# Work on all nodes moved from the gates' stage into the stage of the edge messages, through two stored tables

## The edit

`NodesAhead` takes the place of `Measure`. In the stage of the edge messages it measures the node rows, normalises them on ScalarE, turns them on TensorE, multiplies them with the upper half of `w_z`, and stores the turned rows and the products in two tables in DRAM. The stage of the gates loads both tables in place of the node rows. It no longer normalises or turns, has one product for `z` in place of two, and adds the stored part on VectorE ahead of the sigmoid. Some delays grow by one group, `psC` has two buffers in place of one, and the candidate's product comes one group later.

```diff
+class NodesAhead:
...
+        self.W = ph.sb("node_wz", [P, D])
+        self.x, self.stats = ph.sb("node_x", [P, R, 2 * T, D]), ph.sb("node_stats", [P, 2, 2 * T, 6])
+        self.mv, self.root, self.minus = (ph.sb(n, [P, 2, 2 * T] + w) for n, w in (
+            ("node_mv", [2]), ("node_root", []), ("node_minus", [])))
+        self.hT, self.z = ph.sb("node_hT", [P, 2, GW]), ph.sb("node_z", [P, 2, GW])
+        self.psU, self.psG = ph.ps("psU", [P, GW]), ph.ps("psG", [P, GW])
...
     def load(self, sp, g, s, back):
         if back == R:
-            sp.wait_ge(self.counted, g - R + 1)
+            sp.wait_ge(self.turned, 2 * (g - R + 1))
         for half in range(2):
             rows = self.x[:, s, half * T:(half + 1) * T, :].rearrange("p j d -> p (j d)")
             sp.dma_start(rows, table_rows(self.table, g * 2 + half)).then_inc(self.loaded[s], 16)
 
+    def store(self, sp, g, s, k, back):
+        columns = bass.ds(g * (2 * GW), 2 * GW)
+        sp.wait_ge(self.hT_ready, 2 * (g + 1))
+        sp.dma_start(self.rows_turned[:, columns], self.hT[:, :, :].rearrange("p h c -> p (h c)")).then_inc(self.hT_kept, 16)
+        sp.wait_ge(self.z_ready, 2 * (g + 1))
+        sp.dma_start(self.gate_part[:, columns], self.z[:, :, :].rearrange("p h c -> p (h c)")).then_inc(self.z_kept, 16)
+
     def vector_parts(self, nc, dve, passed):
         def count(g, s, k, back):
             dve.wait_ge(self.loaded[s], (k + 1) * 32)
-            if back == R:
-                dve.wait_ge(self.measured, g - R + 1)
             for j in range(2 * T):
-                i = nc.vector.bn_stats(self.stats[:, s, j, :], self.x[:, s, j, :])
+                i = nc.vector.bn_stats(self.stats[:, s % 2, j, :], self.x[:, s, j, :])
             i.then_inc(self.counted, 1)
 
         def measure(g, s, k, back):
+            if back >= 2:
+                dve.wait_ge(self.factors, g - 1)
             wait_apart(dve, self.counted, g + 1, passed)
...
-        def keep(g, s, k, back):
-            at = bass.ds(g * (2 * T), 2 * T)
-            dve.wait_ge(self.measured, g + 1)
...
+        def invert(g, s, k, back):
             dve.wait_ge(self.rooted, g + 1)
-            nc.vector.tensor_copy(self.sh.mean[:, at], self.mv[:, s, :, 0]).then_inc(self.kept, 1)
-            nc.vector.reciprocal(self.sh.scale[:, at], self.root[:, s, :]).then_inc(self.kept, 1)
...
-    def take_root(self, nc, act):
+            nc.vector.reciprocal(self.root[:, s % 2, :], self.root[:, s % 2, :]).then_inc(self.inverted, 1)
...
+        def centre(g, s, k, back):
+            dve.wait_ge(self.inverted, g + 1)
+            if back >= 2:
+                dve.wait_ge(self.normed, g - 1)
+            nc.vector.scalar_tensor_tensor(self.minus[:, s % 2, :], self.mv[:, s % 2, :, 0], -1.0, self.root[:, s % 2, :],
+                                           ALU.mult, ALU.mult).then_inc(self.factors, 1)
+        return count, measure, invert, centre
...
+    def scalar_parts(self, nc, act, passed):
...
-def message_edges(nc, sh, so, tag, table, w1, b1, w2, b2):
+
+        def normalise(g, s, k, back):
+            act.wait_ge(self.factors, g + 1)
+            for j in range(2 * T):
+                i = nc.scalar.activation(self.x[:, s, j, :], self.x[:, s, j, :], ACT.Relu, scale=self.root[:, s % 2, j:j + 1],
+                                         bias=self.minus[:, s % 2, j:j + 1])
+            i.then_inc(self.normed, 1)
+
+        def keep_turned(half):
+            def keep(g, s, k, back):
+                act.wait_ge(self.turned, 2 * g + half + 1)
+                if back:
+                    wait_apart(act, self.hT_kept, 16 * g, passed)
+                    act.wait_ge(self.product, 2 * (g - 1) + half + 1)
+                nc.scalar.activation(self.hT[:, half, :], self.psU[:, :], ACT.Copy).then_inc(self.hT_ready, 1)
+            return keep
+
+        def keep_product(half):
+            def keep(g, s, k, back):
+                act.wait_ge(self.product, 2 * g + half + 1)
+                if back:
+                    act.wait_ge(self.z_kept, 16 * g)
+                nc.scalar.activation(self.z[:, half, :], self.psG[:, :], ACT.Copy).then_inc(self.z_ready, 1)
+            return keep
+        return take_root, normalise, keep_turned(0), keep_turned(1), keep_product(0), keep_product(1)
+
+    def tensor_parts(self, pe):
+        def turn(half):
+            def turn(g, s, k, back):
+                if half == 0:
+                    pe.wait_ge(self.normed, g + 1)
+                    if back:
+                        pe.wait_ge(self.hT_ready, 2 * g)
+                else:
+                    pe.wait_ge(self.hT_ready, 2 * g + 1)
+                for j in range(T):
+                    i = pe.transpose(self.psU[:, j * P:(j + 1) * P], self.x[:, s, half * T + j, :], self.sh.ident[:, :])
+                i.then_inc(self.turned, 1)
+            return turn
+
+        def multiply(half):
+            def multiply(g, s, k, back):
+                pe.wait_ge(self.hT_ready, 2 * g + half + 1)
+                if half == 1 or back:
+                    pe.wait_ge(self.z_ready, 2 * g + half)
+                pe.matmul(self.psG[:, :], self.W[:, :], self.hT[:, half, :], start=True, stop=True).then_inc(self.product, 1)
+            return multiply
+        return turn(0), turn(1), multiply(0), multiply(1)
+
+
+def message_edges(nc, sh, so, tag, table, w1, b1, w2, b2, wz, rows_turned, gate_part):
...
-        every = Measure(ph, sh, table)
...
-                every.load(sp, g, s, back)
-            over_groups(sp, EG, (load, 0))
+                nodes.load(sp, g, s, back)
+
+            def store_nodes(g, s, k, back):
+                nodes.store(sp, g, s, k, back)
+            over_groups(sp, EG, (load, 0), (store_nodes, 4))
+            sp.wait_ge(nodes.hT_kept, 16 * EG)
+            sp.wait_ge(nodes.z_kept, 16 * EG)
...
-            count_all, measure_all, keep_all = every.vector_parts(nc, dve, passed)
-            over_groups(dve, EG, (messages, 3), (count, 0), (measure, 0), (owners, 2), (count_all, 0), (invert, 0), (norm_rows, 0),
-                        (measure_all, 0), (keep_all, 1))
-            dve.wait_ge(every.kept, 2 * EG)
+            count_nodes, measure_nodes, invert_nodes, centre_nodes = nodes.vector_parts(nc, dve, passed)
+            over_groups(dve, EG, (messages, 3), (count, 0), (measure, 0), (invert_nodes, 1), (owners, 2), (centre_nodes, 1),
+                        (count_nodes, 0), (invert, 0), (norm_rows, 0), (measure_nodes, 0))
...
-            over_groups(pe, EG, (turn, 1), (second_layer, 2), (add_up, 3), (first_layer, 1))
+            turn0, turn1, multiply0, multiply1 = nodes.tensor_parts(pe)
+            over_groups(pe, EG, (turn, 1), (turn0, 2), (second_layer, 2), (multiply0, 2), (add_up, 3), (turn1, 2), (first_layer, 1),
+                        (multiply1, 2))
...
-            over_groups(act, EG, (every.take_root(nc, act), 1), (hide, 2), (transposed, 1), (take_root, 0), (store, 4))
-
-
-def gated_nodes(nc, sh, so, tag, table, wz, wr, wh, bz, br, bh, out, wT, a_source):
+            root_nodes, normalise_nodes, turned0, turned1, product0, product1 = nodes.scalar_parts(nc, act, passed)
+            over_groups(act, EG, (root_nodes, 1), (hide, 2), (turned0, 2), (transposed, 1), (take_root, 0), (product0, 2),
+                        (store, 4), (turned1, 2), (normalise_nodes, 1), (product1, 2))
...
-        x, res, hT, new = (ph.sb(n, [P, H, T * D]) for n in ("x", "res", "hT", "new"))
-        xn, aT, z, r, t, above = (ph.sb(n, [P, 2, GW]) for n in ("xn", "aT", "z", "r", "t", "above_mean"))
+        res, new = (ph.sb(n, [P, H, T * D]) for n in ("res", "new"))
+        hT, z_part = ph.sb("hT", [P, R, GW]), ph.sb("z_part", [P, H, GW])
+        aT, z, r, t, above = (ph.sb(n, [P, 2, GW]) for n in ("aT", "z", "r", "t", "above_mean"))
         weighted = ph.sb("weighted", [P, T, D])
-        psH, psA, psZ, psR, psC, psO, psU = (ph.ps(n, [P, GW]) for n in ("psH", "psA", "psZ", "psR", "psC", "psO", "psU"))
+        psA, psZ, psR, psO, psU = (ph.ps(n, [P, GW]) for n in ("psA", "psZ", "psR", "psO", "psU"))
+        psC = ph.ps("psC", [P, 2, GW])
...
             def load(g, s, k, back):
                 spread.load(sp, g, s % H, min(back, H))
+                if back == R:
+                    sp.wait_ge(mixing, (g - R + 1) * 3)
+                sp.dma_start(hT[:, s, :], rows_turned[:, bass.ds(g * GW, GW)]).then_inc(hT_in[s], 16)
                 if back >= H:
-                    sp.wait_ge(normed, g - H + 1)
-                sp.dma_start(x[:, s % H, :], table_rows(table, g)).then_inc(loaded[s % H], 16)
+                    sp.wait_ge(z_summed, g - H + 1)
+                sp.dma_start(z_part[:, s % H, :], gate_part[:, bass.ds(g * GW, GW)]).then_inc(part_in[s % H], 16)
 
             def load_res(g, s, k, back):
                 if back >= H:
                     sp.wait_ge(added, g - H + 1)
```

(113 more changed lines are left out.)

16 lines of the change are left out of this document (7 added, 9 removed).

## The computation

```python
h = jnp.maximum(_layernorm(x, axis=-1), 0.0)
msg_input = jnp.concatenate([h[src], h[dst], edge_feats], axis=-1)
messages = jax.nn.relu(msg_input @ W_msg1 + b_msg1) @ W_msg2 + b_msg2
agg = jax.ops.segment_sum(messages, dst, num_segments=n)
hx = jnp.concatenate([h, agg], axis=-1)
z = jax.nn.sigmoid(hx @ W_z + b_z)
r = jax.nn.sigmoid(hx @ W_r + b_r)
h_tilde = jnp.tanh(jnp.concatenate([r * h, agg], axis=-1) @ W_h + b_h)
x = x + (1.0 - z) * h + z * h_tilde
```

## The kernel as it stood

| | |
|---|---|
| time, median of 3 runs | 4506.94 us (4504.23 to 4508.85) |
| the profiled execution: time, span | 4506.82 us, 4504.2 us |
| share of the span busy: PE, DVE, ACT, POOL | 77%, 73%, 43%, 60% |
| matmuls of the edge messages (psM, L1620) start, first to last | 2436.5 to 2921.3 us |
| matmuls of the update gate (psZ, L1853) start, first to last | 2945.0 to 3673.8 us |
| mean of one ACT copy of 128x512 out of PSUM (L1880) | 587 ns |
| `edges_all_x<-x`, 256 KB, from issue to landing | 3.0 us |

### One profiled run, no edit

The page is one execution under the profiler, slowest core; times in us unless marked ns, Lnnn a source line. Parts: engine busy times, 40 slices in busy tenths (PEclk is TensorE's granted clock), DMA queues, the critical chain, the costliest instruction groups (busy, mean ns, idle before and its releaser), DMA issues. The chain is left out here.

```text
span 4504.2 us, 81739 instructions
## 1 busy us (share of the span) xinstructions
PE 3464.8 (77%) x16704; PEld 2398.3 (53%) x16704; DVE 3286.3 (73%) x12234; ACT 1923.5 (43%) x4228; POOL 2684.7 (60%) x3536
## 2 busy tenths in 40 slices
PE   4665466999767999956796888899999968854443
PEld 2332234888434999933584555555555545544443
DVE  8776675888433888857676888779999988864443
ACT  5776234888333333323331333356666656620000
POOL 0566574222575655577556777567777767636666
PEclk9898798999898999989997888899999989986666
DMA  0332122555222555522495333243444421123333
GB/s 14 97 92 64 44 51 71 164 164 164 69 52 72 187 191 189 185 57 51 158 339 173 109 105 104 74 122 121 122 122 122 122 84 51 48 46 54 54 52 35
DMA packets 370965, 472.27 MB, mean 105 GB/s; under 512 B 114270, under 2 KB 194568, under 8 KB 370774
## 3 DMA queue, kind: packets, MB, share of 16 engines
q1 hardware_dynamic: 242296, 277.66, 21.0%
q0 software_dynamic: 72128, 90.82, 9.7%
q10 hardware_dynamic: 56448, 102.79, 6.4%
HBM read 353.44 MB, written 117.58 MB: 105 GB/s over the span
## 5 line engine op out<-in xcount | busy, mean ns | idle before, releaser
L1026 POOL COPY nodes_cut<-sums_by_node 128x128 f32 x1568 | 481.4, 348 | 484.0 <-PE nodes_psK L1037 399.5
L936 PE MATMUL edges_psS<-edges_own,edges_x 128*128 128x512 f32 (+3 forms) x1176 | 404.5, 494 | 290.1 <-issue 123.9
L936 PEld LDWEIGHTS edges_psS<-edges_own,edges_x 128*128 128x128 f32 x1176 | 236.6, 211 | 549.5 <-issue 444.1
L1539 POOL DMA_INDIRECT edges_x<-x,edges_ends x392 | 373.9, 954 | 135.0 <-issue 119.2
L2191 POOL DMA_INDIRECT out<-attend_sum_sums,attend_sum_to x196 | 309.3, 1578 | 187.9 <-DMA out<-attend_sum_sums,attend_sum_to 114.0
L258 PE MATMUL attend_sum_psS<-attend_sum_msg,attend_sum_eq 128*128 128x128 f32 x980 | 210.7, 406 | 267.7 <-DVE attend_sum_msg L2156 267.7
L1250 PE MATMUL nodes_psP<-nodes_weights,nodes_hT 128*128 128x256 f32 x1568 | 373.5, 381 | 0.0
L258 PEld LDWEIGHTS attend_sum_psS<-attend_sum_msg,attend_sum_eq 128*128 128x128 f32 x980 | 198.8, 312 | 280.0 <-DVE attend_sum_msg L2156 215.2
L714 POOL DMA_INDIRECT sorted_records<-spread_records,spread_to x196 | 191.9, 979 | 239.6 <-DVE spread_to L647 184.1
L1051 PE MATMUL nodes_psP<-nodes_sum_rows,nodes_place 128*128 128x128 f32 x2352 | 331.7, 284 | 0.0
L1046 ACT ACTIVATE nodes_sum_rows<-nodes_psK 128x512 f32<-128x512 f32 x392 | 232.9, 594 | 193.0 <-PE nodes_psK L1037 190.5
(11 more groups left out here) (288 smaller groups left out, 9307.0 us busy)
## 6 DMA issues: line engine op xcount, KB each, us to landing
nodes_rank_row<-rank_rows SPq DMA_DIRECT2D x392, 128.0 KB
x<-nodes_new ACTq DMA_DIRECT2D x196, 256.0 KB, 4.4
nodes_x<-x SPq DMA_DIRECT2D x196, 256.0 KB, 4.3
h<-nodes_h ACTq DMA_DIRECT2D x98, 256.0 KB, 2.8
nodes_x<-h SPq DMA_DIRECT2D x98, 256.0 KB
edges_all_x<-x SPq DMA_DIRECT2D x98, 256.0 KB, 3.0
nodes_res<-x SPq DMA_DIRECT2D x98, 256.0 KB, 4.2
out<-nodes_new ACTq DMA_DIRECT2D x98, 256.0 KB, 4.6
```

What stands on the lines that cost most here:

```text
L936: i = pe.matmul(psS[:, s % 2, 0:w], x[:, s, j, :], own[:, s % 2, j, 0:w], start=j == T - 1, stop=j == 0)
L1026: i = nc.gpsimd.tensor_copy(self.cut[:, s % 2, j * P:(j + 1) * P], self.so.sums[:, bass.ds(at, P)])
L1539: pool.indirect_dma_start(x[:, s, j, :], None, table, at).then_inc(gathered[s], 16)
```

## Expected

The prediction took VectorE to bound the gates' stage (about 50 us less) and GpSimd's gathers to set the edge stage's rhythm (about 35 us more with the moved work), ending some 15 us earlier: 4492 us, range 4435 to 4555 us.

## Timing with the edit

New time over old: 1.0329, so slower.

| | before | after |
|---|---|---|
| time, median | 4506.73 us (4504.23 to 4508.85) | 4657.4 us (4656.81 to 4659.66) |
| span of the profiled execution | 4504.2 us | 4655.1 us |
| edge stage: psM matmuls, first to last start (of their weight loads) | 2436.5 to 2921.3 us | 2439.2 to 2924.7 us |
| gates' stage: psZ matmuls, first to last start (of their weight loads) | 2945.0 to 3673.8 us | 2950.5 to 3814.9 us |
| gates' stage per group, that stretch over 97 | 7.51 us | 8.91 us |

The ratio after to before is 1.0329, 95% interval 1.0315 to 1.0344: slower by 3.3%. The edge stage took in all the moved work and kept its length (484.8 and 485.5 us). The gates' stage, from which work was taken, grew by 136 us between its first and last psZ matmul (864.4 for 728.8 us). Of the rest, 5.5 us lie ahead of the first psZ matmul and 9.8 us behind the last.

A forecast was written before the change was run, and what follows sets the result against it.

The forecast's parts named there:

- the gathers set the rhythm of the edge stage: Edge stage: eight GpSimd gathers of 0.95 us and the issue gaps before them make a group's 9.9 us.
- the edge stage takes in the moved work for about 35 us: Edge stage: with the moved work a group takes 10.6 us in place of 9.9, about 35 us more.
- the wait for the stores: Edge stage: ScalarE, about 8 us in a single-buffered chain, waits for two 512 KB stores to land.
- the condition: Edge stage: TensorE's work fits in 9.9 us only if the granted clock rises from 0.84.
- VectorE's work sets the rhythm of the gates, at about 7.1 us per group: Gates' stage: VectorE, without idle time, sets near 7.1 us per group in place of about 7.6, about 50 us less.
- the 0.42 us that VectorE was to gain: Gates' stage, per group: VectorE loses 1.10 us of normalising, gains an addition like the one of 0.68 us.
- The strongest way to the other side: Edge stage: clock stays 0.84 or store waits close an 11.5 us loop; costs 80 us, gates return 40; about 4547 us.
- the 0.35 given to "slower": Whole kernel: chance 0.35 that the change makes it slower by over 0.2%.
- the gates' stage would lose TensorE's and VectorE's work: Gates' stage, 98 groups: TensorE loses a 0.86 us product and four transposes, VectorE 1.10 us of normalising; about 50 us less.

## Review

### Why the prediction was wrong

The measured outcome is 4657.4 us for 4506.7, slower by 150.7 us. 4492 us was predicted. Of the 150.7 us, 136 lie in the stage of the gates between the first and the last product for z. **The main cause is two closed loops in the stage of the gates, made by the new schedule and not by the moved work.** One goes through the order of the parts on VectorE, where the product of r and h now stands second in a step in place of fifth, so that three more parts (statistics, the addition for z, the weighing) stand between it and the centring. Its turn, read with the other loop opened, was 8.15 us. The other goes through z: the mixing that reads it comes one group later while z keeps two buffers, so that the addition for z waits for a mixing of the same step. This was the longer one: in the changed kernel one turn in the timeline took 9.36 us, and a group 8.91 us in the mean. With the product of r and h and the addition for z moved back behind statistics and weighing, which takes the weighing out of both loops, the kernel took 4595.4 us, with a third buffer for z alone 4574.8 us, with both 4412.2 us. Each loop alone holds the stage (8.28 us per group with the order mended, 8.02 with the third buffer, 6.40 with both), so either edit gives only 62 or 83 us, and both give 245. With all delays of the gates' stage put back and two buffers it took 4568.0 us, as with the third buffer. The mixing was not put back by itself; that its delay is the one that closes the loop through z follows from the addition's wait in the code and from the third buffer, which changes nothing but that wait. In the kernel before, the product moved to second place, with nothing else changed, cost 211 us (4721.4 for 4510.1 us). That the moved work, the tables and the addition are not the cause is shown by the kernel with both edits, which has them all and is 97.8 us faster than the one before. Nor is the clock: the kernel before with the product moved had 1.00 in its gates' stage, between 3200 and 3400 us, and so had the one with the third buffer, between 3100 and 3600 us.

Point by point:

- That the gathers set the rhythm of the edge stage: right. 80 gathers in 100 us before and after.
- That the edge stage takes in the moved work for about 35 us: wrong in size, it cost under 1 us (485.5 for 484.8 us from its first to its last message product). The term that was mis-sized is the wait for the stores. ScalarE waited 17.5 us in all for the turned rows to be stored and 8.1 us for the products, between 2450 and 2900 us, and these waits fitted into the 9.9 us of the gathers. TensorE's work fitted as the granted clock rose from a mean of 0.84 to 1.00, which the prediction had named as the condition. It had been busy 86% before and was then busy 98%. The Trainium skill, "TensorE: Matmul & The Clock Gate", Part 1, says that the gate's ratio follows how busy the engine has recently been; these two rows agree. The busy share of a long stretch does not tell the clock by itself, though: in the gates' stage with a third buffer for z TensorE was busy 80 to 81% between 3100 and 3600 us and had 1.00.
- That VectorE's work sets the rhythm of the gates, at about 7.1 us per group: this is the step that failed. It took the sum of an engine's work for the length of a group, and looked at neither the order of the parts nor the number of buffers, though both stood in the diff. The stage came to 8.91 us per group with VectorE busy 56%, about 5 us of each group. The term was also too large as a sum of work: even with both edits VectorE was busy 87% of 6.40 us, about 5.6 us, and what set the 6.40 us was again a loop, the one through the order, at 6.41 us, with TensorE busy 98%. (A slip in the sum by itself: the 0.42 us that VectorE was to gain make 41 us over 98 groups, where about 50 were taken.)
- The strongest way to the other side was told as a loop of ScalarE through the stores in the edge stage, or a clock that stays at 0.84 there. A loop there was, but in the other stage and through other engines, so the 0.35 given to "slower" was not for what happened.
- That the gates' stage would lose TensorE's and VectorE's work was right: the kernel with both edits is 97.8 us faster than the one before, and its products for z, first to last, take 620.8 us for 728.8, 108 us less, where the prediction reckoned 50 us for the gates.

The trace of the changed kernel by itself showed the loop through z. The Trainium skill, "Perfetto Trace Analysis", section "Identifying Performance Opportunities", says that the same gap, repeated on the engine that should be saturated, can mean that the next tile can't be allocated, for want of buffers. The rows agree: VectorE's addition waited for the mixing in 96 of 98 groups, 124.1 us in all, and a third buffer was worth 82.6 us. The other loop has nothing to do with buffers. Its wait stood in the trace of the changed kernel too (168.1 us in front of the product of r and h, between 3100 and 3700 us), and with the third buffer it was the only one that VectorE had left (172.0 us).

Left open: what the 9.8 us behind the last product for z are was not looked into, and the candidate's later product and its second PSUM buffer were not run apart. All delays put back with two buffers took 4568.0 us, the grown delays with three buffers 4574.8 us; so with the new order in place the growth of the delays brought nothing. Whether it helps with the old order was not tried.

### What to carry to other kernels

In a software pipeline with a fixed order per engine, the sum of each engine's work is only a lower bound. Before a part is moved or delayed, draw what it waits for within the same step, through all engines and back, and add that loop up; and when a consumer moves one group later, count the buffers of everything that it frees. All engines partly idle, each waiting for the next in a circle, is the sign of such a loop, and mending one loop may only bring the next to light. So two edits that seem to fall short alone (62 and 83 us here) can be worth far more together (245 us).

### What the runs showed of the hardware

Some of VectorE's operations are longer when one of GpSimd's runs as they start. The product of r and h took 693 ns at the least in the kernel after, and 1687 ns in the mean before. The timeline of before:

```profile
3199.68 1.60 POOL L1817 TENSOR_TENSOR nodes_t<-nodes_t,nodes_z 128x512 f32<-128x512 f32 x1
```

```profile
3200.07 1.75 DVE L1758 TENSOR_TENSOR nodes_r<-nodes_r,nodes_hT 128x512 f32<-128x512 f32 x1
```

GpSimd's operation ends at 3201.28, the product at 3201.82, 0.54 us later, as if it had done most of its work only from then on. The Trainium skill, "SBUF — State Buffer", section "SBUF: two separate sides", says that the two engines share one pair of ports as a lock, and that the later one blocks, where VectorE's operation has two inputs in SBUF and GpSimd's reads SBUF. The trace agrees with it. It is not only operations with two large inputs: the marks of the nodes' places, which have one, took 1182 ns in the mean before, where GpSimd's last mixing operation ran as they started (3201.35 to 3202.95, the marks at 3202.04), and 452 ns after.

```profile
L1753 DVE TENSOR_SCALAR nodes_place<-nodes_rank_row,lane_number 128x512 f32<-128x512 bf16 x98 | 115.8, 1182 | 0.0
```

```profile
L1825 DVE TENSOR_SCALAR nodes_place<-nodes_rank_row,lane_number 128x512 f32<-128x512 bf16 x98 | 44.3, 452 | 3.5 <-DMA nodes_rank_row<-rank_rows 3.5
```

So VectorE's "100% busy" before held time in which it was blocked: the weighing took 1244 ns in the mean before, 839 ns after, 1691 ns with the third buffer alone and 696 ns with both edits, by where in the step GpSimd's operations fell. What VectorE's work takes is not fixed but depends on the schedule, and the 7.1 us of the prediction were read from a schedule in which it was blocked for part of the time. The statistics show no such spread: 273 to 281 ns each in the mean in all these kernels, also where GpSimd ran beside them.
